# Edge stages of a graph network: deeper buffers, coarser requests for free places, and a longer lag of the segment products

**Profile.** One profiled execution on the slowest core, in us unless ns is written; L12 is line 12 of the kernel. 1 busy time (PEld: TensorE's weight loads), 2 busy tenths in 40 slices (PEclk: granted clock), 3 DMA queues, 4 the chain that ended last, 5 costly groups with the idle time before them and its releaser, 6 DMA issues. The chain is left out here.

```text
span 3574.6 us, 93325 instructions
## 1 busy us (share of the span) xinstructions
PE 3012.3 (84%) x25312; PEld 2707.6 (76%) x25312; DVE 2700.0 (76%) x8634; ACT 2379.9 (67%) x5642; POOL 1827.2 (51%) x1782
## 2 busy tenths in 40 slices
PE   4975556777657779998999987999989999969998
PEld 3743335555433369897999986999989999969998
DVE  9999967888546688885777764666657777649998
ACT  3779927777532368886777753666657777638999
POOL 0000052677755533335556776555555567766664
PEclk9999979999879999999999998999999999989999
DMA  0027725777539989996666642999976666428987
GB/s 20 2 92 226 226 71 165 221 219 211 151 101 330 337 287 362 360 360 232 215 208 200 192 129 88 322 328 326 326 242 215 206 204 191 138 82 287 296 294 244
DMA packets 460716, 777.83 MB, mean 218 GB/s; under 512 B 113688, under 2 KB 115864, under 8 KB 460392
## 3 DMA queue, kind: packets, MB, share of 16 engines
q1 hardware_dynamic: 355046, 548.85, 46.5%
q10 hardware_dynamic: 67714, 147.73, 11.7%
q0 software_dynamic: 37632, 77.15, 9.1%
HBM read 451.50 MB, written 321.78 MB: 216 GB/s over the span
## 5 line engine op out<-in xcount | busy, mean ns | idle before, releaser
L885 DVE SCALAR_TENSOR_TENSOR edges_acc<-edges_acc,keep,edges_ps_a 128x128 f32 (+1 forms) x2352 | 819.8, 349 | 322.5 <-issue 140.2
L853 POOL DMA_INDIRECT ring<-table_p,esrc x784 | 768.4, 980 | 422.6 <-issue 216.7
L1013 PE MATMUL edges_ps_m<-ring,ident 128*128 x3136 | 621.8, 281 | 87.9 <-issue 34.8
L1014 PE MATMUL edges_ps_m<-edges_q_ring,edges_turned 128*128 x3136 | 617.8, 279 | 0.0
L1013 PEld LDWEIGHTS edges_ps_m<-ring,ident 128*128 128x128 f32 x3136 | 487.4, 196 | 93.5 <-issue 54.5
L1014 PEld LDWEIGHTS edges_ps_m<-edges_q_ring,edges_turned 128*128 128x128 f32 x3136 | 487.8, 196 | 0.0
L981 ACT ACTIVATE edges_msg<-edges_ps_m 128x512 f32<-128x512 f32 x392 | 234.1, 597 | 377.2 <-PE edges_ps_m L1014 374.9
L870 DVE TENSOR_TENSOR edges_onehot<-iota,drel 128x512 f32<-128x512 f16 x441 | 304.2, 691 | 172.2 <-PE edges_ps_a L1023 168.2
L853 POOL DMA_INDIRECT ring<-table_h,esrc x344 | 328.5, 955 | 187.1 <-PE edges_ps_a L1038 93.5
L1023 PE MATMUL edges_ps_a<-edges_onehot,edges_msg 128*128 128x128 f32 x3136 | 418.1, 277 | 0.0
L1023 PEld LDWEIGHTS edges_ps_a<-edges_onehot,edges_msg 128*128 128x128 f32 x3136 | 386.2, 194 | 0.0
(11 more groups left out here) (315 smaller groups left out, 6843.5 us busy)
## 6 DMA issues: line engine op xcount, KB each, us to landing
table_z<-nodes_z_t SPq DMA_DIRECT2D x196, 256.0 KB, 5.0
table_p<-nodes_p_out SPq DMA_DIRECT2D x196, 256.0 KB
table_q<-nodes_q_out ACTq DMA_DIRECT2D x196, 256.0 KB
edges_q_ring<-table_q SPq DMA_DIRECT2D x196, 256.0 KB, 4.9
edges_d_ring<-table_d ACTq DMA_DIRECT2D x98, 512.0 KB
table_t<-edges_acc SPq DMA_DIRECT2D x196, 256.0 KB
nodes_in_a<-table_t SPq DMA_DIRECT2D x196, 256.0 KB
nodes_in_z<-table_z SPq DMA_DIRECT2D x196, 256.0 KB, 4.4
```

Source lines behind the costliest of these rows:

```text
L853: nc.gpsimd.indirect_dma_start(out=ring[:, e % RE * W:e % RE * W + P], out_offset=None, in_=table[:, :], in_offset=bass.IndirectOffsetOnAx ...
L885: nc.vector.scalar_tensor_tensor(out=to, in0=to, scalar=m.keep[:, s:s + 1], in1=ps_a[:, i % AR, where(j):where(j) + F], op0=ALU.mult, op1= ...
L1013: nc.tensor.matmul(to, m.ident[:], rows[j], start=True, stop=False)
L1014: last = nc.tensor.matmul(to, turned[:, i % QR, j * P:(j + 1) * P], slots[j], start=False, stop=True)
```

**Timings so far.**

| what | value |
|---|---|
| median of 3 executions | 3573.95 us (3570.1 to 3577.89) |
| the profiled execution, its own time | 3576.28 us |
| its span in the profile | 3574.6 us |
| TensorE (PE) busy, share of the span | 3012.3 us, 84% |
| VectorE (DVE) busy | 2700.0 us, 76% |
| ScalarE (ACT) busy | 2379.9 us, 67% |
| GpSimd (POOL) busy | 1827.2 us, 51% |
| product records at lines 1013 and 1014 (`combine`) | 3136 each in both layers |
| product records at line 1023 (`segment`) | 3136 in both layers |
| gathers of `table_p` at line 853 | 784 in both layers |
| first and last product of `combine` | 1637.0 us and 3198.4 us from the span's start |

**Computes.**

```python
for l in range(2):
    m = jnp.concatenate([h[row], h[col]], axis=-1)        # row = src, col = dst
    m = jax.nn.relu(m @ msg_W1[l].T + msg_b1[l])
    m = m @ msg_W2[l].T + msg_b2[l]
    agg = jax.ops.segment_sum(m, col, num_segments=N)
    upd = jnp.concatenate([h, agg], axis=-1) @ upd_W[l].T + upd_b[l]
    h = _layer_norm(h + upd, ln_g[l], ln_b[l])
```

**Change tried.** In the stages of the layers, `ps_m`, `msg` and `ps_a` have four places instead of three; the one-hots six instead of three; `turned` six instead of three, filled four batches ahead instead of two; the segment products run three batches behind instead of two. GpSimd waits for free places before every fourth tile instead of every second, then for the places of all four. In the convolution's stage the sizes stay.

```diff
-HR, QR, BEHIND = 3, 3, 2
+HX, HR, QR, TR, EARLY, BEHIND = 3, 6, 4, 6, 4, 3
...
+STEP = 4
 AHEAD = 24
...
-    AR = 3 if degrees else QR
+    AR, HB = (3, HX) if degrees else (QR, HR)
...
-        onehot = sb("onehot", [P, HR, 4, P])
+        onehot = sb("onehot", [P, HB, 4, P])
         if not degrees:
-            turned, msg = sb("turned", [P, QR, CH]), sb("msg", [P, QR, CH])
+            turned, msg = sb("turned", [P, TR, CH]), sb("msg", [P, QR, CH])
...
+                step = 2 if degrees else STEP
                 for g in range(first, NCHUNK):
                     for e in range(4 * g, 4 * g + 4):
-                        if e % 2 == 0 and e >= AHEAD:
-                            k = (e - AHEAD) // 2
-                            if k % 24 == 0 or e == 4 * first:
+                        if e % step == 0 and e >= AHEAD:
+                            k = (e - AHEAD + step) // 2 - 1
+                            if k % 24 < step // 2 or e == 4 * first:
                                 ends = load(mybir.EngineType.Pool, m.pair_end[0:1, k // 24 * 8:k // 24 * 8 + 8])
                             pool.wait_ge(s_seg if degrees else s_pq, third(ends, k))
...
                 def hot(i):
-                    if i >= HR:
-                        dve.wait_ge(s_seg, i - HR + 1)
+                    if i >= HB:
+                        dve.wait_ge(s_seg, i - HB + 1)
...
-                        if i >= QR:
-                            act.wait_ge(s_pq, i - QR + 1)
-                        to = turned[:, i % QR, :]
+                        if i >= TR:
+                            act.wait_ge(s_pq, i - TR + 1)
+                        to = turned[:, i % TR, :]
...
-                    turn(0)
-                    turn(1)
+                    for i in range(EARLY):
+                        turn(i)
                     for i in range(NB):
-                        if i + 2 < NB:
-                            turn(i + 2)
+                        if i + EARLY < NB:
+                            turn(i + EARLY)
                         act.wait_ge(s_pq, i + 1)
                         if i >= QR:
                             act.wait_ge(s_seg, i - QR + 1)
...
-                for i in range(NB + 2):
+                for i in range(NB + BEHIND):
                     batch(i)
```

More of the change, by code:

```diff
@@ L867, in hot @@
                 def hot(i):
-                    if i >= HR:
-                        dve.wait_ge(s_seg, i - HR + 1)
-                    nc.vector.tensor_tensor(onehot[:, i % HR, :, :], m.iota[:, 0:P].unsqueeze(1).to_broadcast([P, 4, P]),
+                    if i >= HB:
+                        dve.wait_ge(s_seg, i - HB + 1)
+                    nc.vector.tensor_tensor(onehot[:, i % HB, :, :], m.iota[:, 0:P].unsqueeze(1).to_broadcast([P, 4, P]),
                                             m.drel[:, 4 * i:4 * i + 4].unsqueeze(2).to_broadcast([P, 4, P]), ALU.is_equal).then_inc(s_hot_v, 1)
@@ L927, in hot_a @@
                     def hot_a(i):
-                        if i >= HR:
-                            act.wait_ge(s_seg, i - HR + 1)
+                        if i >= HB:
+                            act.wait_ge(s_seg, i - HB + 1)
                         for j in range(4):
-                            nc.scalar.activation(onehot[:, i % HR, j, :], m.iota[:, 0:P], ACT.Abs, bias=m.minus_drel[:, 4 * i + j:4 * i + j + 1]).then_inc(s_gap, 1)
+                            nc.scalar.activation(onehot[:, i % HB, j, :], m.iota[:, 0:P], ACT.Abs, bias=m.minus_drel[:, 4 * i + j:4 * i + j + 1]).then_inc(s_gap, 1)
                         act.wait_ge(s_gap, 4 * (i - i // SHARE) + 4)
-                        nc.scalar.activation(onehot[:, i % HR, :, :], onehot[:, i % HR, :, :], ACT.Relu, bias=m.one[:], scale=-1.0).then_inc(s_hot, 1)
+                        nc.scalar.activation(onehot[:, i % HB, :, :], onehot[:, i % HB, :, :], ACT.Relu, bias=m.one[:], scale=-1.0).then_inc(s_hot, 1)
                     for c in range(XR):
@@ L1013, in combine @@
                         nc.tensor.matmul(to, m.ident[:], rows[j], start=True, stop=False)
-                        last = nc.tensor.matmul(to, turned[:, i % QR, j * P:(j + 1) * P], slots[j], start=False, stop=True)
+                        last = nc.tensor.matmul(to, turned[:, i % TR, j * P:(j + 1) * P], slots[j], start=False, stop=True)
                     last.then_inc(s_pq, 1)
@@ L1022, in segment @@
                     for j in range(4):
-                        last = nc.tensor.matmul(ps_a[:, i % QR, j * P:(j + 1) * P], msg[:, i % QR, j * P:(j + 1) * P], onehot[:, i % HR, j, :], start=True, stop=True)
+                        last = nc.tensor.matmul(ps_a[:, i % QR, j * P:(j + 1) * P], msg[:, i % QR, j * P:(j + 1) * P], onehot[:, i % HB, j, :], start=True, stop=True)
                     last.then_inc(s_seg, 1)
@@ L1037, in sum_rows @@
                     for j in range(4):
-                        last = nc.tensor.matmul(ps_a[:, i % AR, where(j):where(j) + F], onehot[:, i % HR, j, :], rows[j], start=True, stop=True)
+                        last = nc.tensor.matmul(ps_a[:, i % AR, where(j):where(j) + F], onehot[:, i % HB, j, :], rows[j], start=True, stop=True)
                     last.then_inc(s_seg, 1)
```

**Effect.** The kernel needs nearly the same time, 0.49% more.

The changed kernel takes 3590.99 us (median of 8 runs, 3589.68 to 3595.82) against 3574.3 us (8 runs, 3570.1 to 3577.89): 16.7 us more, ratio 1.0049, 95% interval 1.0038 to 1.0060. The prediction had 3580 us with 3590 as its upper end, so the direction is right and the size is not.

The account below looks back on a forecast made before the run. TensorE was taken to set the pace for most of each edge stage, GpSimd in the last third, VectorE at the end. 2 x (2 + 1.8) = +7.6 us, less what the batch grid hides, about +6 us: 3580 us, range 3567 to 3590.

Parts of the forecast that it names:

- deeper buffers can't help where TensorE has no gap: Most of each layer's edge stage: TensorE sets the pace without waits, so deeper messages, sums, masks and one-hots gain nothing.
- fewer requests save nothing: Last third of each stage: gathers start every 1.25 us with a 0.30 us gap, releaser named or not, so nothing saved.
- what the coarser request costs at the handover: Where GpSimd takes over: the first gather waits for two tiles more, up to 2.5 us, taken as 2 us a layer.
- the grid of batches: Later gathers: the batch grid hides part of their delay, lowering the sum from +7.6 us to about +6 us.
- the drain: End of each layer: the third batch of lag adds VectorE's sums, 1.50 us with about 0.25 us before, about 1.8 us.
- The other side: Gather-bound third: deeper buffers let TensorE run closer behind the gathers, some 5 us a layer, 3564 us; over 0.2% faster: 0.15.

**Why the prediction was right in its direction and wrong in its size.**

The prediction said 3580 us, 3567 to 3590, and held a time within 0.2% of before to be the likeliest. The changed kernel takes 3590.99 us, 16.7 us or 0.5% more. Some terms used below: a gather is GpSimd's fetch of one edge tile, and there are 392 in a layer, numbered from 0. The handover is the point in each layer at which GpSimd becomes the pace instead of TensorE, near gather 208. The drain is the time from the start of a layer's last relu to the end of its last sum.

**The main cause.** GpSimd asks for free places before every fourth tile, for all four, and so stays closer behind TensorE. Of the 16.6 us by which the two layers of the profiled execution are longer, 10.7 us arise here, between gathers 208 and 240: 47.5 us in each layer instead of 42.1. Of these, 3.4 us are a gap that comes with the coarse requests but whose cause is not known (below); the largest part, 6.1 us, is waiting for places. With the coarse requests alone put into the kernel before, that stretch took the same 47.5 us and the kernel 3587.5 us instead of 3574.7, 12.8 us more. With requests by two put back alone into the changed kernel, the stretch took 42.1 us again and the kernel 3585.1 us instead of 3591.0. In the opposite test, the changed kernel with equally coarse requests for places 28 tiles back instead of 24 took 3581.6 us. The second cause is the segment products' lag of three batches: a layer ends 6.6 us after the start of its last relu instead of 4.5, 2.1 us twice.

The costs don't add up neatly. Requests by four alone cost 12.8 us and everything else alone 10.4 us, in sum 23 against 16.7. The last relu of a layer starts 8.4 us after the last gather in the profile of the changed kernel. It starts 10.0 and 11.1 us after it in the profile of the one part and 10.0 and 8.6 us in that of the other, 6.2 us more in all, because TensorE was granted the lower clock in the last batches. So most of the surplus in these profiles is the clock's.

**Right: deeper buffers can't help where TensorE has no gap.** There were 450 product records in 50 us before in the first two thirds of a layer, and 444 to 450 after. VectorE no longer waits before its one-hots (168 us for segment products before, 0.1 us in all after), and none of that appeared as time. The deeper one-hots even cost TensorE a little. From the relu of batch 20 to that of batch 150 it takes 348.4 us in each layer of the three kernels with one-hots in three places, and 349.7 and 349.5 us in the changed kernel; in the five kernels with six places it is 348.5 to 350.0 us. Why was not tested.

**Right: fewer requests save nothing.** Outside of waits, gathers keep starting 1.25 us apart with 0.30 us between them.

**Wrong in size: what the coarser request costs at the handover.** The prediction took it as two tiles of GpSimd's own pace, at most 2 x 1.25 = 2.5 us and likely 2 us a layer, and even took something off for the grid of batches, 1.6 us of its sum of 7.6. The last gather comes 5.5 and 6.9 us later. The step that failed is to fix the handover in place and to count in gathers. While TensorE is the pace, a place comes free when a batch ends, so that two tiles more are one batch, 2.67 us: counted from TensorE's own progress, gather 200 starts 2.68 us later in both layers (12.63 us before the relu of batch 118 in the kernel before, 9.95 us in the changed one). And the handover itself moves. Before, the last long wait (3.17 us) stood before gather 208, and GpSimd ran freely from there; with requests by four it waited another 3.35 us before gather 216, instead of 0.30. That is 3.0 us of the 5.3 that the stretch from gather 208 to gather 240 is longer.

The rest of it stood in no term of the prediction. A gap of 2.06 us before gather 217, for which the profile shows no releaser, stands in every kernel with requests by four and in none by two; it adds 1.8 us in layer one and 1.6 in layer two, and its cause is open. Gathers that begin while VectorE writes a one-hot are longer, which adds 0.8 to 0.9 us, and some short waits are shorter. That the sum comes near two batches, 5.3 us, is therefore no sign that the delay is rounded to whole batches. That the handover moves was shown with the coarse requests alone (a wait of 3.36 us before gather 216, gather 240 at 378.2 us) and by places 28 tiles back (no long wait there, gather 240 at 369.2 us, though the gap before gather 217 stayed).

**Nearly right: the drain.** One more batch of four sums was priced at 1.50 us and 0.25 us before it, 1.8 us a layer. At the very end batches of sums follow each other every 2.09 us, and the drain grew by 2.1 us. The kernel before has this spacing too: its last two batches of sums start at 3199.64 and 3201.74 us. The 0.25 us were read from a batch of sums 12 us ahead of the layer's last relu. With requests by two, the lag back at two made the drain 4.5 us again and the time 3578.1 us instead of 3585.1. In the changed kernel itself, the lag back at two restored the drain, but its median stayed at 3591.2 us, and its runs (3585.1 to 3600.4 us) are too wide to show the gain.

**Left out of the sum: the one-hots slow the gathers.** A gather that begins while VectorE writes a one-hot is longer, and with six places for one-hots more gathers meet one: from gather 220 on 60 and 57 of them instead of 53 and 51. Their durations from there on sum to 172.4 and 172.7 us instead of 171.2 and 171.4, 1.2 to 1.3 us a layer. With one-hots back in three places (requests by two) the sum was 171.4 and 171.3 us, and with six places 173.0 and 173.4.

**The other side did not come.** It was said that the deeper buffers might let TensorE run closer behind the gathers, for 5 us a layer. TensorE is released by the gathers' own announcements; its last relu starts 8.4 us after the last gather both before and after.

The parts of the two layers, 5.1 + 6.3 us by gather 240, 0.5 + 0.6 us to the last gather and 2.1 + 2.1 us of drain, make 16.6 us in one profile of each kernel; the medians differ by 16.7. Three things stay open: the gap before gather 217, why six places of one-hots cost TensorE time, and what decides where the granted clock falls at the end of a layer. What such a fall costs is shown by the eight profiles. In the five of 16 layers in which the clock averaged 0.50 to 0.67 from 3 to 8 us after the last gather, the last relu came 10.0 to 11.1 us after it, and in the eleven with a clock of 1.00 there 8.4 to 8.6 us.

**What to carry to other kernels.**

When work passes from one engine's pace to another's, the lead that the later bottleneck has built up by then is worth nearly its own time: shortening it delays the whole rest. With four tiles more of it, gather 240 came 9.0 and 8.5 us earlier here, the last gather 7.2 and 6.5 us. Price a coarser wait in the units in which the waited-for engine releases, a whole batch here, and look for the last long wait before the handover, because it may move. A deeper buffer gained nothing here, because the engine that sets the pace had no gaps. The longer lag in the software pipeline cost its one more round at the end of both stages. The parts of such a change may cost more alone than together, so read each part's stretch of the trace as well as its time.

**What the runs showed of the hardware.**

A gather's issue on GpSimd is held up by a one-hot on VectorE. From gather 220 to 391 of layer one before, 53 gathers start during a one-hot; 41 of them take over 1 us, and none of the other 119 does (mean 0.945 us), even where a one-hot starts during the gather. Of the same kind, from the timeline of the kernel with coarse requests alone (start, duration):

```profile
3194.44 0.94 POOL L855 DMA_INDIRECT ring<-table_p,esrc  x1 [0.30 <-issue]
...
3195.38 0.69 DVE L872 TENSOR_TENSOR edges_onehot<-iota,drel 128x512 f32<-128x512 f16 x1 [4.44 <-PE edges_ps_a L1025]
3195.68 1.21 POOL L855 DMA_INDIRECT ring<-table_p,esrc  x1 [0.30 <-issue]
```

The one-hot ends at 3195.38 + 0.69 = 3196.07 us and the gather at 3196.89, 0.82 us later. Gathers that start 0.6 us before the end of a one-hot take 1.41 us, those that start 0.3 us before it 1.12 us, those within the last 0.1 us 0.94 us. From 0.12 us of one-hot left to 0.60 us, the gather's end lies 0.81 to 0.82 us behind the one-hot's end. One gather of this layer that started together with a one-hot (7 ns behind it) was not lengthened (0.95 us). The Trainium skill, page "SBUF — State Buffer", section "SBUF: two separate sides", says that VectorE and GpSimd share a pair of ports as an exclusive lock, that the side that comes second is blocked and does not share, and that a VectorE operation with two inputs in SBUF, as a one-hot is, takes the pair only against a GpSimd operation that reads SBUF. These durations agree with the lock for the gather: it waits for the one-hot to end and is not slowed in proportion. Whether it is the gather's reading of its offsets from SBUF that is blocked, no run here shows.

In every kernel with requests by four, GpSimd has a gap of 2.06 us before gather 217 that no releaser explains, in both layers; with requests by two, there is none in that place. Before gather 113 the gap is in all eight kernels (2.06 and 2.07 us). It stands at fixed places of GpSimd's program, and its cause wasn't tested.
